# Four layers of attention and routed experts: the experts' products in plain fp32, attention values as stationary strips, keys of layer 2 made ahead

### What does this kernel compute?

```python
scores = jnp.einsum('bhqd,bhkd->bhqk', qh, kh) / sqrt(d)     # 64 x 64 for each sequence and head
probs = jax.nn.softmax(jnp.where(mask, scores, -inf), axis=-1)
ctx = jnp.einsum('bhqk,bhkd->bhqd', probs, vh)               # vh = ctx_1024 @ Wv + bv
out = ctx.reshape(B, S, HID) @ Wo + bo

w, idx = jax.lax.top_k(softmax(xt @ Wg.T), 2)
h = silu(einsum('td,ehd->teh', xt, W1)) * einsum('td,ehd->teh', xt, W3)
y = einsum('te,ted->td', cw, einsum('teh,edh->ted', h, W2))  # cw: weights of the two experts

# layer 2's experts
h = relu(einsum('td,edh->eth', xf, w1) + b1[:, None, :])
y = einsum('eth,ehd->etd', h, w2) + b2[:, None, :]
```

### What does the change do?

The experts' weights are loaded straight into WB, once, and each product is one fp32 matmul; the splits of weights, inputs and hidden values go. In the attention of layers 0, 1 and 3 the values become the stationary operand, in strips of 32 columns with zeros between, and the output comes out transposed; the denominators of layers 0 and 1 come from further matmuls with a constant. The mask's product uses four copies of the mask at partitions 0, 32, 64 and 96. The value bias is multiplied by the output weight and added to the output bias. Layer 2's keys are made for all tokens at the end of layer 1's experts. The ranks and the slots of the first half of the tokens are made inside the attention loop.

```diff
@@ tensor engine, small attention
-                    for j in range(H // 2):
-                        w = PAIR[dk]
-                        if j % 4 == 0:
-                            pe.wait_ge(s["pt_ready"], 2 * a + (j // 4 + 1) * (2 // G))
-                        mm = pe.matmul(psO[:, 2 * w * j:2 * w * (j + 1)].rearrange("p (b c) -> p b c", b=2),
-                                       probT[:, j, :],
-                                       v2[dk][:, bass.ds(t, 1), :, w * j:w * (j + 1)].rearrange("p a b c -> p (a b) c"),
-                                       start=True, stop=True, skip_group_check=True)
+                    pe.wait_ge(s["pt_ready"], 2 * a + 2)
+                    U = 2 if dk == 8 else 1
+                    for b in range(2):
+                        cols = slice(b * S, (b + 1) * S)
+                        for u in range(U):
+                            for m in range(4):
+                                w = v2[8][:, 2 * t + b, m, u, :] if dk == 8 else v2[16][:, 2 * t + b, m, :]
+                                mm = pe.matmul(psO[32 * m:32 * m + 32, cols], w, probT[:, U * m + u, cols],
+                                               start=(u == 0), stop=(u == U - 1), skip_group_check=True)
+                    if l < 3:
+                        for u in range(2):
+                            for m in range(4):
+                                mm = pe.matmul(psO[32 * m:32 * m + 32, P:2 * P], c("den8")[:, 32 * u:32 * u + 32],
+                                               probT[:, 2 * m + u, :], start=(u == 0), stop=(u == 1),
+                                               skip_group_check=True)
                     mm.then_inc(s["pv_done"], 1)
-                def turn_output(t):
-                    ...
-                    pe.transpose(psM[:, 0:P], on[:, :], c("ident")).then_inc(s["ot_done"], 1)
@@ tensor engine, experts
-                        pe.matmul(o, xhi[j % 3][:, :], weights(j, 0, *cols), start=True, stop=False,
-                                  skip_group_check=True)
-                        pe.matmul(o, xhi[j % 3][:, :], weights(j, 1, *cols), start=False, stop=False,
-                                  skip_group_check=True)
                         if l == 2:
-                            pe.matmul(o, pick2[:, j:j + 1].to_broadcast([P, P]), b2w[:, 0:HIDDEN[2]],
-                                      start=False, stop=False, skip_group_check=True)
-                        pe.matmul(o, xlo[j % 3][:, :], weights(j, 0, *cols), start=False, stop=True,
+                            pe.matmul(o, pick2[0:E, j:j + 1].to_broadcast([E, P]), b2w[:, 0:HIDDEN[2]],
+                                      start=True, stop=False, skip_group_check=True)
+                        pe.matmul(o, xT[j % 3][:, :], weights(j, b * n, (b + 1) * n), start=(l != 2), stop=True,
                                   skip_group_check=True).then_inc(s["u_done"], 1)
...
                     for k in range(KT[l]):
-                        hi, lo = (w[j % 3][:, k * P:(k + 1) * P] for w in (hhi, hlo))
-                        cols = UPW[l] + k * P, UPW[l] + (k + 1) * P
-                        pe.matmul(o, hi, weights(j, 0, *cols), start=(k == 0 and l != 2), stop=False,
-                                  skip_group_check=True)
-                        pe.matmul(o, hi, weights(j, 1, *cols), start=False, stop=False, skip_group_check=True)
-                        mm = pe.matmul(o, lo, weights(j, 0, *cols), start=False, stop=(k == KT[l] - 1),
-                                       skip_group_check=True)
+                        mm = pe.matmul(o, hT[j % 3][:, k * P:(k + 1) * P],
+                                       weights(j, UPW[l] + k * P, UPW[l] + (k + 1) * P),
+                                       start=(k == 0 and l != 2), stop=(k == KT[l] - 1), skip_group_check=True)
@@ tensor engine, keys of layer 2 (called after the experts of layer 1; keys(t) leaves the loop of layer 2)
+            def wide_keys():
+                pe.wait_ge(s["load_wide"], 16)
+                for i in range(16):
+                    j, h = i // 2, i % 2
+                    if i >= 6:
+                        pe.wait_ge(s["k2v_ready" if h else "k2a_ready"], i // 2 - 2)
+                    pe.matmul(PS[:, i % 6, :], wid[:, 1024 + j * P:1024 + (j + 1) * P],
+                              cx[:, h * HALF:(h + 1) * HALF], start=True, stop=True).then_inc(s["k2_done"], 1)
@@ vector engine, experts, ahead of the sum of yb into X
+                if l == 1:
+                    for j in range(8):
+                        a = PARAMS["bk2"][0] + j
+                        dve.wait_ge(s["k2_done"], 2 * j + 2)
+                        dve.tensor_scalar(kt2[:, j, HALF:N], PS[:, (2 * j + 1) % 6, :], par[:, a:a + 1], None, ALU.add
+                                          ).then_inc(s["k2v_ready"], 1)
@@ vector engine, small attention
                 def normalise_out(t):
-                    ...
+                    link(dve.reciprocal(rden[:, :], psO[:, P:2 * P]))
+                    if later(l, t):
+                        dve.wait_ge(s["out_done"], a0 + t)
+                    dve.tensor_tensor(oT[:, 0, :], psO[:, 0:P], rden[:, :], ALU.mult).then_inc(s["ot_ready"], 1)
@@ scores, mask
-                            mm = pe.matmul(psG[:, g, :].rearrange("p (h k) -> p h k", h=heads), bselb[:, :],
-                                           mbias[:, l, t:t + 1, :].to_broadcast([2, heads, S]),
+                            mm = pe.matmul(psG[:, g, :].rearrange("p (h k) -> p h k", h=heads), bselb[32 * g:32 * g + 2, :],
+                                           mbias[32 * g:32 * g + 2, l, t:t + 1, :].to_broadcast([2, heads, S]),
```

More of the change, by code:

```diff
@@ L126, in build @@
         km_small = km[:, :, :].rearrange("p b n -> p (b n)").rearrange("p (r n) -> p r n", r=4)
[L127 to L132, removed]
+        kt2 = sb("kt2", [P, 8, N])
+        v2_both = sb("v2", [P, 2 * T * 8 * 32])
+        v2 = {8: v2_both[:, :].rearrange("p (n m u c) -> p n m u c", m=4, u=2, c=32),
+              16: v2_both[:, 0:2 * T * 4 * 32].rearrange("p (n j c) -> p n j c", j=4, c=32)}
         below_top, exps_r, score_r, keep_r, rank_r, square_sum, slot_f = (
@@ L148, in build @@
         dest_i = sb("dest_i", [P, NT], I32)
[L150 to L156, removed]
+        WB = sb("WB", [P, E * max(PW)])
+        b2w = sb("b2w", [E, BIAS])
+        pick2 = sb("pick2", [P, NT])
         hb = sb("hb", [P, 2, 512])
         zero = hb[:, :, :].rearrange("p r n -> p (r n)")[:, 0:ROWS // P * XW // 13]
-        b2cut = hb[:, :, :].rearrange("p r n -> p (r n)")[:, 0:BIAS]
         with ExitStack() as attn:
@@ L280, in _, with load_weights @@
             sp.dma_start(wid[:, 0:2048], wb).then_inc(s["load_wb"], 16)
[L281 to L291, removed]
+            sp.dma_start(b2w[:, :], bias2).then_inc(s["load_bias"], 16)
+            def load_weights(l):
+                W = WB[:, 0:E * PW[l]].rearrange("p (e n) -> p e n", e=E)
+                for e in range(E):
+                    sp.dma_start(W[:, e, MADE[l]:PW[l]], packs[l][e, :, :]).then_inc(s["w_loaded"], 16)
+            load_weights(0)
+            sp.wait_ge(s["zeros_ready"], 2)
             sp.dma_start(xs.rearrange("(p r) c -> p (r c)", p=P).rearrange("p (a n) -> p a n", a=13),
@@ L294, in _ @@
                          ).then_inc(s["xs_zeroed"], 16)
-            for e in range(2, E):
-                load_pack(0, e)
+            sp.wait_ge(s["wba_done"], E // 2)
+            sp.dma_start(wid[:, :], wide).then_inc(s["load_wide"], 16)
             for l in range(LAYERS):
[L298 to L304, removed]
                 sp.wait_ge(s["scattered"], 16 * 2 * T * (l + 1))
@@ L321, in _ @@
                 if l + 1 < LAYERS:
-                    for e in range(2, E):
-                        load_pack(l + 1, e)
+                    load_weights(l + 1)
             for h in range(2):
@@ L346, in _ @@
             pool.wait_ge(s["load_par"], 16)
[L348 to L363, removed]
             for l in range(LAYERS):
@@ L410, in _ @@
                                    ALU.add).then_inc(s["bo_added"], 1)
[L411 to L414, removed]
+                if l != 2:
+                    for t in range(2, T):
                         mask_keys(t)
-                    cut_low(l, t - 2) if l != 2 else cut_low(l, t - 1)
-                for e in range(E - 2 if l != 2 else E - 1, E):
-                    cut_low(l, e)
                 if l == 0:
-                    cut_made()
                     pool.wait_ge(s["xs_zeroed"], 16)
@@ L482, in gate_factors, with value_bias @@
                         mm.then_inc(s["wba_done"], 1)
+            def value_bias(l):
+                if l == 0:
+                    pe.wait_ge(s["load_par"], 16)
+                pairs = [(PARAMS["bv2"][0] + j, wid[:, 3072 + j * P:3072 + (j + 1) * P]) for j in range(8)] if l == 2 \
+                    else [(PARAMS[f"bv{l}"][0], attn_w(l, 3))]
```

(115 more changed lines are left out.)

312 lines of the change are left out of this document (99 added, 213 removed).

### Where does the old version spend its time?

One profiled execution on the slowest core, in us unless ns is written; L12 is line 12 of the kernel. 1 busy time (PEld: TensorE's weight loads), 2 busy tenths in 40 slices (PEclk: granted clock), 3 DMA queues, 4 the chain that ended last, 5 costly groups with the idle time before them and its releaser, 6 DMA issues.

```text
span 777.8 us, 14129 instructions
## 1 busy us (share of the span) xinstructions
PE 537.4 (69%) x4371; PEld 444.6 (57%) x4371; DVE 420.9 (54%) x1319; ACT 289.6 (37%) x689; POOL 263.1 (34%) x244
## 2 busy tenths in 40 slices
PE   5899840699398822998379988616999457730992
PEld 3588710477176711998268876415999335520872
DVE  5445461364568471554667676443554467772552
ACT  3434350465265301665035545301433233300561
POOL 5231027155154243234312213071333233135353
PEclk9555585699778555999599999856999765555896
DMA  8510041220122101120101111011110111001212
GB/s 339 175 39 17 0 166 48 53 66 25 54 87 89 55 24 52 47 54 17 55 2 56 37 48 51 13 48 42 43 42 18 55 35 51 17 18 51 60 51 94
DMA packets 27343, 44.64 MB, mean 57 GB/s; under 512 B 5182, under 2 KB 16976, under 8 KB 26888
## 3 DMA queue, kind: packets, MB, share of 16 engines
q1 hardware_dynamic: 22136, 34.73, 14.5%
q0 software_dynamic: 4992, 8.48, 3.4%
q10 hardware_dynamic: 144, 0.52, 0.2%
HBM read 30.39 MB, written 15.14 MB: 59 GB/s over the span
## 4 chain that ended last, share of the span: by engine, by line
PE 58%; DVE 14%; POOL 9%; issue 8%; DMA 6%; ACT 4%; SPq 1%; DVEq 0%; POOLq 0%; ACTq 0%
POOL xs L428 8%; PE PS L540 7%; PE PS L814 4%; PE PS L528 4%; PE PS L800 4%; PE PS L816 4%; PE PS L817 3%; PE PS L785 3%; PE PS L787 3%; PE PS L792 3%; PE PS L601 2%; DMA yb<-ys 2%; PE PS L611 2%; PE PS L662 2%; PE PS L653 2%
## 5 line engine op out<-in xcount | busy, mean ns | idle before, releaser
L434 POOL DMA_INDIRECT ys<-yo,dest_i x92 | 90.5, 984 | 166.1 <-ACT yo L1079 155.6
L353 POOL TENSOR_TENSOR WB<-pack,WB 128x512 fp32r<-128x512 f32 (+3 forms) x32 | 61.6, 1924 | 109.2 <-ACT WB L926 109.2
L428 POOL DMA_INDIRECT xs<-XM,slot_i x64 | 63.4, 990 | 89.0 <-ACT XM L871 55.4
L1465 DVE TENSOR_TENSOR hlo<-PS,hhi 128x256 fp32r<-128x256 f32 (+2 forms) x92 | 48.3, 525 | 82.0 <-ACT hhi L1072 81.9
L768 PE MATMUL PS<-con,xt 128*128 128x128 f32 x92 | 27.7, 301 | 86.2 <-DMA xt<-xs 86.2
L814 PE MATMUL PS<-WB,hhi 128*128 x253 | 71.2, 281 | 3.0 <-issue 0.6
L816 PE MATMUL PS<-WB,hhi 128*128 x253 | 70.6, 279 | 0.0
L817 PE MATMUL PS<-WB,hlo 128*128 x253 | 69.7, 276 | 0.0
L540 PEld LDWEIGHTS PS<-v,probT 128*128 128x128 f32 x320 | 63.7, 302 | 7.2 <-issue 7.0
L540 PE MATMUL PS<-v,probT 128*128 128x36 f32 (+1 forms) x320 | 64.8, 379 | 4.0 <-ACT probT L919 3.6
L1086 ACT ACTIVATE xhi<-PS 128x128 fp32r<-128x128 f32 x92 | 25.3, 275 | 107.0 <-PE PS L768 107.0
(11 more groups left out here) (193 smaller groups left out, 1252.0 us busy)
## 6 DMA issues: line engine op xcount, KB each, us to landing
xt<-xs SPq DMA_DIRECT2D x92, 65.0 KB
pack<-in_pack SPq DMA_DIRECT2D x8, 544.0 KB, 3.8
xs<-hb SPq DMA_DIRECT2D x1, 4225.0 KB, 18.9
yb<-ys SPq DMA_DIRECT2D x8, 512.0 KB, 4.4
pack<-in_pack SPq DMA_DIRECT2D x8, 512.0 KB, 3.7
pack<-in_pack SPq DMA_DIRECT2D x8, 320.0 KB, 2.9
pack<-in_pack SPq DMA_DIRECT2D x8, 256.0 KB, 2.6
wid<-in_wide SPq DMA_DIRECT2D x1, 2048.0 KB, 8.9
```

Source lines behind the costliest of these rows:

```text
L353: ins = pool.tensor_tensor(WB[:, at + PW[l] + M:at + 2 * PW[l]], pack[u][:, 0:W], WB[:, at + M:at + PW[l]].bitcast(F32), ALU.subtract)
L428: pool.indirect_dma_start(xs, bass.IndirectOffsetOnAxis(slot_i[:, 2 * t + k:2 * t + k + 1], 0), XM[:, t, k, :], None).then_inc(s["scattere ...
L434: pool.indirect_dma_start(ys, bass.IndirectOffsetOnAxis(dest_i[:, j:j + 1], 0), yo[r][:, :], None, bounds_check=2 * N - 1, oob_is_err=Fals ...
L1465: dve.tensor_tensor(hlo[j % 3][:, 0:W], psHT[:, j % 2, 0:W], hhi[j % 3][:, 0:W].bitcast(F32), ALU.subtract).then_inc(s["h_split"], 1)
```

### How long did it take before?

| | |
|---|---|
| time, median of 3 (lowest to highest) | 774.95 us (773.55 to 775.4) |
| the profiled execution: its time, its span | 779.65 us, 777.8 us |
| busy: PE, PEld, DVE, ACT, POOL | 537.4, 444.6, 420.9, 289.6, 263.1 us |
| mean granted TensorE clock | 0.762 |
| attention of layers 0, 1, 2, 3 (windows of the span) | 22 to 87, 205 to 272, 387 to 496, 627 to 682 us |
| experts of layers 0, 1, 2, 3 | 143 to 190, 306 to 368, 531 to 603, 717 to 765 us |
| granted clock in those attention windows | 0.52, 0.70, 0.98, 0.52 |
| granted clock in those experts' windows | 0.95, 0.95, 0.96, 0.92 |
| the chain that ended last, by engine | PE 58%, DVE 14%, POOL 9%, issue 8%, DMA 6%, ACT 4% |
| the chain, largest lines | POOL `xs` L428 8%, PE L540 7%, L814 4%, L528 4%, L800 4%, L816 4%, L817 3%, L785 3% |

### Did it help?

Run time went down by 2.9%.

| | before | after |
|---|---|---|
| time, median of 3 (lowest to highest) | 774.95 us (773.55 to 775.4) | 751.74 us (750.82 to 754.34) |
| the profiled execution: time in the records (span) | 777.8 us | 749.9 us |
| mean granted TensorE clock | 0.762 | 0.793 |
| busy: PE, PEld, DVE, ACT, POOL | 537.4, 444.6, 420.9, 289.6, 263.1 us | 502.7, 341.9, 373.8, 236.1, 189.3 us |

The ratio of the times is 0.9712 (95% interval 0.9669 to 0.9754): 23 us faster. The forecast was 738 us, range 716 to 762.

A forecast was written before the change was run, and what follows sets the result against it. Most of the span was taken to belong to TensorE's queue. Terms 17 + 8 + 5 + 3 + 16 + 2 + 12 + 2 - 15 - 7.5 = 42 us; with a little kept in hand, 738 us, range 716 to 762.

The forecast's parts named there:

- Layer 0's attention: Layer 0's attention: values in four column strips overlap, mask and output turn cost less; 2.1 us a tile, 17 us gained.
- Layers 1 and 3: Attention of these layers: 8 us gained in layer 1, 5 us in layer 3, where VectorE gets one more pass.
- Overlap of the strips: Attention values: four column strips should overlap as the score row strips do, 2.0 us a tile with denominators, from 3.26 us.
- other side: Attention, layers 0 and 1: column strips don't overlap, some 4 us a tile lost, about 800 us; slower given 0.06.
- Experts of layer 2: Layer 2's experts: fp32 bias, four times 0.23 us becomes 1.79 us; a tile gains 0.65 us, 15 us lost in all.
- Experts of layers 0, 1 and 3: Experts there: three passes become one fp32 product; up costs 0.2 us more, down saves about as much; together 3 us less.
- Keys of layer 2: Keys leave layer 2's attention, 1.98 us times eight, 16 us gained; sixteen products after layer 1's experts give 7.5 us back.
- smaller bias work: Layer 2's attention: less bias work there saves 2 us.
- Earlier scatters of the router: Earlier placing of the first half lets GpSimd's scatters start sooner: 4 us in each of three layers, 12 us.

### Why was the prediction right, and where its terms were off?

The direction and the size held (23 us faster where 37 were forecast, from terms that add up to 42.5; the time lies inside the range), and the main cause was named: in the attention of layers 0 and 1 TensorE's work per tile had set the pace, and the exchange of the operands (32 columns of values stationary, the probabilities moving) cut it. In the two profiled executions, which differ by 27.9 us, these two stages gave 35.7 us and the other stages that gained 43.0 us together; layer 2's experts took 40.0 us back, the end of layer 1 7.5 us, and what lies between the stages 3.4 us. With the probabilities made stationary again and all else of the change kept, the kernel took 765.4 us against 747.4 us on the same chip: 18 us hang on this exchange alone. In the two profiles it is 16.1 us in layer 0 and 13.8 us in layer 1, less 9.5 us in layer 2's experts, where the clock happened to rise earlier.

That the sum came so near is in part luck. The attention of layers 0 and 1 and the experts of layers 0, 1 and 3 gave 25.1 us more than forecast, and layer 2's experts alone took 25.0 us more.

- **Layer 0's attention, 17 us forecast, 25.4 measured.** The forecast summed TensorE's work at 1.2 GHz and took 2.1 us a tile off it. That part was right: an early tile, still at this clock, took 6.03 us, where 7.85 - 2.1 = 5.75 us were expected. It missed that the clock would rise to 2.4 GHz inside the stage (0.84 in the mean, 0.52 before). Then VectorE set the pitch at 4.23 us: with its 0.96 us reciprocal left out of seven of eight tiles the tile fell to 3.78 us. The Trainium skill (TensorE: Matmul & The Clock Gate, Part 1) says that activity releases the clock; before the change TensorE was busy 62.0 of 67.7 us in this stage at a granted clock of 0.52, so what the records call busy did not release it there, and the measurement decides. Of the 25.4 us some 10 remain with the exchange undone, and which of the other parts (the mask in four row strips, the output that need not be turned, the splitting that left ScalarE and GpSimd) gave them is open. Layers 1 and 3 came near their terms, 10.3 us for 8 and 3.4 us for 5.
- **Overlap of the strips, the condition of the "other side".** The forecast feared some 4 us more a tile without it. When all products of one strip followed each other, where the four strips had taken turns, the values took 0.7 us more and the tile 0.27 us. No run here had strips that don't overlap at all.
- **Experts of layer 2, 15 us lost by forecast, 40 measured: the mis-sized term.** The forecast priced the bias by its columns, as an fp32 product like the others (0.89 us for 512). With the bias spread over 128 rows, of which 120 are zero (the kernel before read 128 rows as well), a tile took 3.38 us against 2.91 us before: 10.8 us over 23 tiles, so this part of the term was sized well, and the whole kernel then took 719 us. But the change also let the bias products use 8 of 128 rows, and that costs twice, which the forecast put at nothing. First, the tile took 4.15 us, 0.77 us more, 17.7 us in all; on average that is 0.19 us for each of the four crossings a tile between such a product and a full one. The Trainium skill (TensorEngine Tiling (Array Packing), Tiling Modes, Key Properties) says that a change of tiling mode drains TensorE. The 0.77 us a tile agree with four such changes, if 8 rows run in another mode, which no run here shows directly. Second, the clock stayed at 1.2 GHz for 33 us while TensorE was busy 31.4 of them; with full rows it rose after 5.6 us. At 7.80 us a tile against 4.15 us, the 27 us beyond the usual delay cost about 27 x (1 - 4.15 / 7.80) = 12.6 us. The three parts add up to 41.1 us.
- **Experts of layers 0, 1 and 3, 3 us forecast, 17.4 measured.** The columns were counted rightly (0.86 us up for 0.70 us, 0.22 us down for 0.33 us), but not the waits that go with the halves: a tile of layer 0 before took about 1.9 us for 1.71 us of products, and now takes exactly its products, 1.63 us. That the waits for the split halves made the difference is read from the two traces; no run put the splits back.
- **Keys of layer 2, 16 us forecast to leave its attention and 7.5 us to come back after layer 1's experts.** What comes back was right: VectorE was held until the last key block, 7.5 us, and with ScalarE taking all key blocks 6.6 of these went. What leaves was too high: an early tile fell by 1.20 us and not 1.98 us, as TensorE now stands still for 0.74 us a tile until ScalarE has copied the values. Whether another order recovers it wasn't tried. With the smaller bias work (2 us) the attention of layer 2 was to gain 18 us, and gained 12.2.
- **Earlier scatters of the router, 12 us forecast, 7.5 measured.** The first half's scatters do start earlier, but GpSimd then idles (in layer 2 the first eight end by 455 us, the second eight begin at 460 us): the slots of the second half end the stage, not GpSimd's sixteen scatters in a row.

### What carries over to other kernels?

When probabilities or any large block are stationary for a few moving columns, try the exchange of the operands: here it shortened TensorE's work and the clock rose as well; then look at once for the engine that sets the next pitch, here VectorE. Before a small product (a bias over 8 rows) is put between full ones, price it as a full product and give it full rows: the bias padded with zeros took 0.86 us, as any product of 512 columns here, while the short form cost 0.77 us a tile more, and with it the clock rose 12 to 33 us after the stage began in place of 5.6 us. An engine that empties PSUM for a product moved out of the way must not be the one that the next stage waits for.

### What did the runs show of the hardware that was not expected?

- TensorE at 1.2 GHz with 31.4 of 33.0 us busy, and at 2.4 GHz 5.6 us after the start with the same products over full rows. The delay with eight rows varied from 12.3 to 33.2 us between six profiles in which this stage's instructions were the same.
- A 128x128 reciprocal on VectorE from PSUM took 0.96 us, where a multiply of the same shape took 0.29 us.
- Two fp32 matmuls of 512 columns took 0.86 us a pair with full rows, 3.7 times the 0.23 us of one fp32r pass. The Trainium skill (FP8 and Floating Point Precision, TensorE Precision Notes) counts four passes for true fp32, and the trace comes near that.
